# A tile's Gram matmuls placed in eighths among the matmuls of layers 1 and 2

### What does this kernel compute?

```python
e = jnp.stack([tbl_f[ids[:, f]] for f in range(26)], axis=1)  
sd = jnp.einsum('bfd,bd->bf', e, dense)
ss = jnp.einsum('bfd,bgd->bfg', e, e)
pairs = ss[:, iu, ju]                        # iu, ju = triu_indices(26, k=1)
z = jnp.concatenate([dense, sd, pairs], axis=1)
h = jnp.concatenate([z, dense], axis=1)      # 128 + 351 + 128
h = jnp.maximum(h @ W_top1 + b_top1, 0.0)    # 607 -> 512
h = jnp.maximum(h @ W_top2 + b_top2, 0.0)    # 512 -> 256
y = h @ W_top3                               # 256 -> 1
```

### What was edited?

The Gram of a tile is cut into eight parts of 16 matmuls (32 passes). In the loop, the first tile's eight parts stand among the matmuls of both halves of layer 1 of the previous block's second tile; the second tile's first four parts stand among those of the second half of layer 1 of the first tile, and its last four among those of its layer 2. The waits that a Gram needs come all together ahead of its first part. The first block is as before.

```diff
--- before.py
+++ after.py
@@ -341,20 +341,30 @@
                     last_mm = pe.transpose(tp[n % 2][:, j, :], src, ident[:, :])
                 last_mm.then_inc(turned, 1)
 
-            def gram(s, i, first):
+            def gram_ready(s, i, first):
                 pe.wait_ge(turned_copied, T * FILLS * s + FILLS * (i + 1))
                 if i == 0:
                     pe.wait_ge(looked_copied, PAIRS * s + PAIRS)
-                for h in range(2):
-                    if not (first and i == 0):
-
-                        pe.wait_ge(gram_copied_act if h == 0 else gram_copied, T * s + i)
-                    for g in range(HALF):
-                        for c in range(GS):
-                            items = eT[:, P * i + GT * c + HALF * h + g, 0:ITEMS]
-                            last_mm = pe.matmul(gm[h][SLOT * c:SLOT * c + ITEMS, g, 0:ITEMS], items, items,
-                                                start=True, stop=True)
+                if not (first and i == 0):
+
+                    pe.wait_ge(gram_copied_act, T * s + i)
+                    pe.wait_ge(gram_copied, T * s + i)
+
+            def gram_part(i, p):
+
+                h = p // 4
+                for g in range(HALF // 4 * (p % 4), HALF // 4 * (p % 4) + HALF // 4):
+                    for c in range(GS):
+                        items = eT[:, P * i + GT * c + HALF * h + g, 0:ITEMS]
+                        last_mm = pe.matmul(gm[h][SLOT * c:SLOT * c + ITEMS, g, 0:ITEMS], items, items,
+                                            start=True, stop=True)
+                if p % 4 == 3:
                     last_mm.then_inc(gram_done, 1)
+
+            def gram(s, i, first):
+                gram_ready(s, i, first)
+                for p in range(8):
+                    gram_part(i, p)
 
 
 
@@ -371,19 +381,25 @@
                     last_mm = pe.transpose(out[0:ZK, k, :], feats[i][:, ZK * k:ZK * k + ZK], ident[:, :])
                 last_mm.then_inc(mx_filled, 1)
 
-            def layer1(i, half, at, parity, feats_at):
+            def layer1(i, half, at, parity, feats_at, gram_of=None, parts=()):
+
                 out = fill(at, parity)
                 for j in range(2):
                     m = 2 * half + j
+                    if gram_of is not None and parts:
+                        gram_part(gram_of, parts[2 * j])
                     pe.matmul(out[:, j, :], w1s[:, P * m:P * m + P], dT[:, i, :], start=True, stop=False)
                     if half == 0 and j == 0:
                         pe.wait_ge(mx_copied, feats_at + 1)
                     for k in range(ZC):
+                        if k == 1 and gram_of is not None and parts:
+                            gram_part(gram_of, parts[2 * j + 1])
                         last_mm = pe.matmul(out[:, j, :], w1[:, k, P * m:P * m + P], featsT[:, k, :],
                                             start=False, stop=(k == ZC - 1))
                 last_mm.then_inc(mx_filled, 1)
 
-            def layer2(at, parity, h1a_at):
+            def layer2(at, parity, h1a_at, gram_of=None, parts=()):
+
                 out = fill(at, parity)
                 for m in range(M2):
                     for k in range(M1):
@@ -393,6 +409,8 @@
                             pe.wait_ge(mx_copied, h1a_at + 2)
                         last_mm = pe.matmul(out[:, m, :], w2[:, k, P * m:P * m + P], h1T[:, k, :],
                                             start=(k == 0), stop=(k == M1 - 1))
+                        if k % 2 == 1 and gram_of is not None and parts:
+                            gram_part(gram_of, parts[2 * m + k // 2])
                 last_mm.then_inc(mx_filled, 1)
 
             def layer3(at, parity, h2_at):
@@ -433,9 +451,9 @@
                         layer3(10 * s - 6, 0, 10 * s - 7)
                     if j == 1:
                         turn_feats(s - 1, 1, 10 * s - 5, 1)
-                gram(s, 0, False)
-                layer1(1, 0, 10 * s - 4, 0, 10 * s - 5)
-                layer1(1, 1, 10 * s - 3, 1, 10 * s - 5)
+                gram_ready(s, 0, False)
+                layer1(1, 0, 10 * s - 4, 0, 10 * s - 5, 0, range(0, 4))
+                layer1(1, 1, 10 * s - 3, 1, 10 * s - 5, 0, range(4, 8))
                 turn(s, 1, 0, False)
                 turn(s, 1, 1, False)
                 layer2(10 * s - 2, 0, 10 * s - 4)
@@ -445,9 +463,9 @@
                 turn(s, 1, 3, False)
                 layer1(0, 0, 10 * s + 1, 1, 10 * s - 1)
                 turn(s, 1, 4, False)
-                layer1(0, 1, 10 * s + 2, 0, 10 * s - 1)
-                gram(s, 1, False)
-                layer2(10 * s + 3, 1, 10 * s + 1)
+                gram_ready(s, 1, False)
+                layer1(0, 1, 10 * s + 2, 0, 10 * s - 1, 1, range(0, 4))
+                layer2(10 * s + 3, 1, 10 * s + 1, 1, range(4, 8))
 
             pe.wait_ge(ident_ok, 1)
             first_block()
```

### Where does the old version spend its time?

One profiled execution on the slowest core, in us unless ns is written; L12 is line 12 of the kernel. 1 busy time (PEld: TensorE's weight loads), 2 busy tenths in 40 slices (PEclk: granted clock), 3 DMA queues, 4 the chain that ended last, 5 costly groups with the idle time before them and its releaser, 6 DMA issues.

```text
span 400.8 us, 14744 instructions
## 1 busy us (share of the span) xinstructions
PE 348.9 (87%) x6528; PEld 334.6 (83%) x6528; DVE 268.0 (67%) x477; ACT 136.2 (34%) x291; POOL 249.7 (62%) x263
## 2 busy tenths in 40 slices
PE   0668645899798989999899989999999989999986
PEld 0558535799698989899889989898989979899986
DVE  4999449778393948768485939587676939490220
ACT  3244221233253234333352325223342325233442
POOL 5887777777767673777577774767477765710000
PEclk9999986999999999999999999999999999999998
DMA  7667553423243222423142323323232413200000
GB/s 234 212 187 248 150 163 80 108 70 96 58 106 87 73 79 59 105 68 96 49 113 76 93 64 84 88 79 79 61 110 61 105 52 93 79 20 0 0 0 2
DMA packets 20403, 35.95 MB, mean 90 GB/s; under 512 B 6589, under 2 KB 9277, under 8 KB 20380
## 3 DMA queue, kind: packets, MB, share of 16 engines
q1 hardware_dynamic: 12188, 18.86, 16.2%
q0 software_dynamic: 8192, 16.79, 15.7%
HBM read 35.62 MB, written 0.01 MB: 89 GB/s over the span
## 4 chain that ended last, share of the span: by engine, by line
PE 79%; DVE 11%; issue 3%; DMA 3%; ACT 2%; SPq 1%; DVEq 0%
PE lk L322 17%; PE lk L324 17%; PE gm L355 13%; PE mx L382 11%; DVE onehot L581 8%; PE mx L394 7%; PE tp L341 7%; PE mx L378 4%; DMA idb<-in_id_columns_dram 3%; DVE table_lo L563 3%; PE mx L402 2%; PE mx L371 2%; ACT eT L473 1%; ACT h2T L508 0%; DVE gram_i L596 0%
## 5 line engine op out<-in xcount | busy, mean ns | idle before, releaser
L298 POOL DMA_INDIRECT rows<-in_tbl_dram,ids_sb x256 | 248.9, 972 | 102.7 <-issue 73.9
L581 DVE TENSOR_SCALAR onehot<-idb,row_of 128x513 fp32r<-128x513 int32 x320 | 211.3, 739 | 39.9 <-PE lk L324 23.7
L322 PE MATMUL lk<-onehot,table_hi 128*128 128x256 f32 x640 | 162.1, 293 | 22.5 <-DVE table_lo L563 18.1
L324 PE MATMUL lk<-onehot,table_lo 128*128 128x256 f32 x640 | 156.9, 285 | 0.0
L322 PEld LDWEIGHTS lk<-onehot,table_hi 128*128 128x128 f32 x640 | 123.5, 193 | 23.2 <-issue 21.4
L324 PEld LDWEIGHTS lk<-onehot,table_lo 128*128 128x128 f32 x640 | 123.2, 192 | 0.0
L355 PE MATMUL gm<-eT 128*27 128x27 f32 x4096 | 54.8, 194 | 19.3 <-issue 8.1
L355 PEld LDWEIGHTS gm<-eT 128*27 128x27 f32 x4096 | 45.3, 105 | 29.7 <-issue 27.1
L588 DVE COPY gram_sb<-gm 128x432 f32<-128x432 f32 x16 | 14.4, 900 | 78.4 <-PE gm L355 78.4
L481 ACT ACTIVATE eT<-tp 128x512 f32<-128x512 f32 (+1 forms) x80 | 46.0, 596 | 60.9 <-PE tp L341 60.8
L382 PE MATMUL mx<-featsT,weights 117*128 117x128 f32 x384 | 56.1, 284 | 0.5 <-issue 0.3
(11 more groups left out here) (29 smaller groups left out, 121.4 us busy)
## 6 DMA issues: line engine op xcount, KB each, us to landing
idb<-in_id_columns_dram SPq DMA_DIRECT2D x40, 258.0 KB, 3.4
weights<-in_tbl_dram SPq DMA_DIRECT2D x10, 512.0 KB, 3.7
rows<-in_tbl_dram,ids_sb POOLq DMA_INDIRECT x256
dense_sb<-in_r_dense_features_dram SPq DMA_DIRECT2D x16, 64.0 KB, 2.0
weights<-in_W_top_dram SPq DMA_DIRECT2D x1, 702.0 KB
weights<-in_W_top_dram SPq DMA_DIRECT2D x1, 512.0 KB, 6.7
gram_i<-in_W_top_dram SPq DMA_DIRECT2D x1, 256.0 KB, 4.0
weights<-in_W_top_dram SPq DMA_DIRECT2D x1, 256.0 KB, 2.7
```

What stands on the lines that cost most here:

```text
L298: pool.indirect_dma_start(rows[t % T][:, x - NM, :], None, tables[f], bass.IndirectOffsetOnAxis(ids_sb[:, t, f:f + 1], 0)).then_inc(rows_i ...
L322: pe.matmul(lk[q % 2][:, h, :], table_hi[:, j, c, :], onehot[u][:, c, BS * h:BS * h + BS], start=(c == 0), stop=False)
L324: last_mm = pe.matmul(lk[q % 2][:, h, :], table_lo[:, j, c, :], onehot[u][:, c, BS * h:BS * h + BS], start=False, stop=(c == VC - 1))
L581: dve.tensor_scalar(onehot[u][:, c, 0:IDP * IDW], idb[n % 2][:, :, 0:IDW], row_of[:, c:c + 1], None, ALU.is_equal).then_inc(onehot_ok, 1)
```

### How long did it take before?

| | before |
|---|---|
| median of 3 executions | 400.0 us (399.93 to 400.1) |
| the profiled execution's own time | 402.9 us |
| its span in the trace | 400.8 us |
| mean granted TensorE clock | 0.978 of full |
| TensorE matmul busy | 348.9 us (87%) |
| TensorE weight load busy | 334.6 us (83%) |
| VectorE busy | 268.0 us (67%) |
| ScalarE busy | 136.2 us (34%) |
| GpSimd busy | 249.7 us (62%) |
| one block of the loop, 191.1 to 235.5 | 44.4 us, of which TensorE matmul is busy 42.5 us |
| in the chain that ended last | TensorE 79%, of it the Gram (L355) 13% |

### What happened to the run time?

New time over old: 1.047, so slower.

The kernel after takes 418.18 us (418.07 to 419.43), the kernel before 399.97 us (398.67 to 400.1): a ratio of 1.047, with a 95% interval of 1.0441 to 1.0499, 18.2 us more. The profiled execution of before was 402.9 us, 2.9 us above its median, so the two spans (400.8 and 415.9 us) differ by only 15.1 us.

What follows compares the result with a forecast made beforehand. TensorE was taken to bound the loop, busy in 42.5 of a block's 44.4 us. The terms 13 + 5 + 1 + 1 made about 20 us more; allowing for some overlap, 417 us was forecast, range 405 to 428.

Steps and rivals of the forecast that it cites:

- the changeovers: Between small and large matmuls around Gram parts: 0.3 us a round trip, seven more, so 2.1 us a tile.
- an overlap: Across the whole sum: some of the changeover may overlap, so 417 us was taken despite about 20 us of added terms.
- cutting the Grams up, less what is saved in supply: In the loop's 14 tiles: 2.1 us of size changes less 1.15 us saved, 0.95 us net a tile, 13 us.
- the second Gram's wait for the last quad, 7 blocks: Ahead of layer 1's second half: TensorE, there at 205.4, waits for the copy ending at 206.13; 0.75 us each, 5 us.
- the first Gram's late features, in the loop: First tile's Gram ends some 3 us later; features ready 3.2 us after its end, just when TensorE turns them; 1 us.
- the end of the kernel: features awaited: In the tail, the last Gram ends later by what stands between its parts, about 1 us.
- What is saved in supply: Per tile: one-piece Gram 4.1 us, short of instructions; eight parts of 32 among large matmuls about 2.85 us, saving 1.15 us.

### Why was the prediction right, and which of its terms were off?

It was right in the direction and in the time, 417 us forecast and 418.2 measured, and its main mechanisms are those that the runs found: the changeovers cost what it said, and the wait is where it said. That the time came out within 1.2 us is luck: two terms were too large and four too small, and they cancelled. It also took 3 us off its sum of 20 for an overlap that it didn't work out. The terms, in us, with what the two traces give, the steady step of a block being taken for all six blocks ahead of the last:

| what | forecast | measured |
|---|---|---|
| cutting the Grams up, less what is saved in supply | 13 | 6.7 |
| the second Gram's wait for the last quad, 7 blocks | 5 | 6.6 |
| more waits in front of the first Gram | 0 | 1.5 |
| the first Gram's late features, in the loop | 1 | 0 |
| the end of the kernel: features awaited | 1 | 2.2 |
| the end of the kernel: lower clock | 0 | 1.2 |
| sum | 20 | 18.2 |

**The main cause** of the 18.2 us is the placement, in two forms of nearly the same size: each Gram is cut up and pays seven more changeovers between small and large matmuls, 6.7 us net of what is saved, and the second tile's Gram waits ahead of work that used to cover its wait, 6.6 us. With only the first tile's Gram in eighths the kernel took 1.0% more than the kernel before (0.6 to 1.4%), with only the wait moved 1.4% more (0.7 to 2.2%). Neither alone is the 18 us; the last 4.9 are waits in front of the first Gram and the end of the kernel.

*Changeovers.* The prediction said that a round trip between a run of small passes and a run of large ones costs 0.3 us, 2.1 us a tile. In the last block, where nothing disturbs either kernel, the part with the lookups, the first Gram and layer 1 grew from 26.60 to 28.73 us; 0.24 us of that is waits in front, 1.9 us is the cutting, 0.27 us for each of seven round trips. So the price was right for eighths; with quarters the last block gave back only 0.19 us for each round trip fewer. A round of 32 small and four large passes takes 0.99 us wherever it stands. Not all of the cutting is changeover: about 1.6 us of the 6.7 are the idle time of 0.25 us ahead of the next block's first lookup, in six blocks. It stands in every kernel here that ends a block with a small part and in none that ends it with layer 2. The forecast didn't have it; whether the turn of the loop or the waits ahead of the lookup make it, no run shows.

*What is saved in supply.* This is the step that was mis-sized. The prediction held that a Gram in one piece is short of instructions and that eighths are not. It took the first 96 weight loads of the undisturbed start, 11.1 ns apart, for the pace that eighths would reach, and so a saving of 1.15 us a tile. With the gathers left out of the kernel before, a Gram in one piece took 2.36 us in place of 4.0, so 1.7 us a tile was to be had, and the loop's tiles got it: their net price is 0.3 us a tile in six blocks and, in the last, where no DMA runs during the Grams and there is nothing to save, 1.9 and 1.2 us. The 1.2 is lower because the last part runs while ScalarE still makes h2: TensorE's wait for that falls from 0.81 to 0.46 us. A pass at the undisturbed pace costs 8.9 ns (2.29 us from a Gram's first pass to the next large one in the last block, by 256). That the two effects stand against each other is shown by the pair without gathers: the old order fell from 401.7 to 385.7 us, the new one stayed at 418.7 us, and the change costs 33 us there instead of 18.

*The second Gram's wait.* Forecast 0.75 us in each of seven blocks; from the start of the last quad's transposes to the next work of TensorE it went from 0.44 to 1.39 us, 0.95 us each, 0.79 of it idle in the records. With that wait's place alone changed, and both Grams in one piece, the kernel took 408.3 us against 401.2 us, 1.4% more (0.7 to 2.2%, 3 to 9 us); in its loop 0.2 us of the 0.95 came back, since the Gram in one piece behind the wait ran faster. The term was put too low because the forecast let TensorE arrive at 205.4, where the next pass of the old order stands at 205.22.

*The first Gram's waits.* Not forecast. The Gram's idle time went from 0.80 us with three waits in front of it to 0.91 us with four and 1.00 us with five (1.04 in the last block), all ended by the same copy of ScalarE: about 0.1 us for each wait more, 1.5 us over seven blocks. In the loop this counts only where the Gram is cut: with four waits and the Gram in one piece the part of a block with the lookups and this Gram stayed at 28.26 us, and only in the last block did it grow by 0.11 us.

*The first Gram's late features.* Forecast to cost 1 us because they would be ready just when TensorE turns them; in the trace after, TensorE never waits for them in the loop, though the margin is small: the last of them is written by 202.20 and TensorE turns them at 202.49. With only the first tile's Gram in eighths the part of a block behind that Gram, from layer 2 of the previous tile to the next block's first lookups, kept its 16.15 us.

*The end.* The forecast saw that the last Gram ends later but counted only what stands between its parts. In the old order the whole of layer 2 ran while VectorE copied, transposed and gathered the last features, and the features were there when TensorE came; in the new one that work starts after layer 2, and TensorE stands idle for 2.03 us. Behind that idle time its granted clock is 1.2 GHz, half: 0.50 from 402.5 to 408.5 us, so that the rows of six passes of layer 1 are 1.49 instead of 0.83 us long. The profile after, by windows (busy us and instructions of TensorE's matmuls and weight loads, VectorE, ScalarE and GpSimd, then the clock, the DMA engines' share and GB/s):

```profile
400.50:402.50 2.00, 0.05 (x1) 0.00 (x0) 1.87 (x9) 0.17 (x1) 0.00 (x0) 0.98 0.00 0
402.50:404.50 2.00, 1.76 (x7) 1.50 (x7) 0.00 (x0) 0.49 (x1) 0.00 (x0) 0.50 0.00 0
404.50:406.50 2.00, 2.00 (x11) 2.00 (x11) 0.00 (x0) 0.00 (x0) 0.00 (x0) 0.50 0.04 8
406.50:408.50 2.00, 2.00 (x11) 2.00 (x11) 0.00 (x0) 0.62 (x2) 0.00 (x0) 0.50 0.00 0
```

The kernel before has a shorter fall there (0.76, 0.50, 0.89 in three windows of 2 us from 389), and the kernel with only the second Gram's waits moved has none, with nearly the same idle times. From the turn of the last features to layer 2 the kernel after took 7.43 us, the kernel before 6.23, and the one with the waits moved 4.60. So the 1.2 us holds for the two profiled executions. The two other kernels that wait for the last features, the one in quarters (2.29 us idle) and the one after without gathers (2.03), took 7.37 and 6.98 us; the two others that don't, the one with only the first Gram in eighths and the one before without gathers, 4.60 and 4.59. The fall thus came in all three profiles with that idle time and in one of four without it. How much of the 1.2 us belongs to the change is open, and if the kernel before mostly runs without a fall, its share is nearer 2.8 us.

*What stays open.* The table takes the same step for all six blocks, but in the two traces the loop's first block takes the same time (46.29 and 46.24 us), and from the second block on they differ by 17.0 us; so that the table adds up to 18.2 is in part chance. Whether the change gains something in the first block was not tested. Nor is it shown what holds the Grams up with the gathers, late instructions or something else. Cutting the Grams into quarters was to take 16 us off the new order and left 416.5 us. Parts of 64 passes already run into gaps in the loop (0.96 in place of 0.74 us), although on average 72 passes in 1.76 us are fewer than the kernel before sustained (256 in 4.1 us), and layer 2 met its wait for h1, which the eighths had covered. Why 64 in a row are too many and 32 are not wasn't tried.

### What carries over to other kernels?

Cutting a run of small matmuls up and mixing it among large ones paid for every change of size, here 0.27 us a round trip, and won back only what the run lost to gaps, here 1.7 us a tile; look for that loss as gaps called issue in the weight loads, and compare a stretch with DMA traffic with one without. When work is cut up and moved ahead of other work, list every wait that it takes along: it is paid when the work that used to stand in front of it now stands behind. Ask what now stands last in an iteration, and in the last iteration what covers the other engines' work after the piece that moved.

### What did the runs show of the hardware?

A run of 128x27 matmuls in four column groups, each with its own weight load, issues at 8.9 ns a pass when undisturbed and at 15.7 ns with the indirect gathers running, in the same loop; large passes show no such gaps, at 0.11 us each. The gathers alone are enough: the first tile's Gram at 191.4 us runs beside them with the DMA engines 16% busy, the second tile's at 207.1 with 37%, and both take about 4 us. Whether the id columns that SyncE loads in 258 KB pieces would do it too isn't shown: with the gathers left out they stay, but from the loop's second block on practically none of them moves during a Gram (0.00 or 0.01 of the DMA engines busy).

Each further wait ahead of the first tile's Gram, behind the one that comes true last, left TensorE idle for about 0.1 us more (0.80, 0.91 and 1.00 us with three, four and five waits).

After TensorE stood idle for 2.03 us at the end its granted clock was half for 6 us, with matmuls back to back in that time. The Trainium skill, "TensorE: Matmul & The Clock Gate", section "What's actually happening", says that the clock is set by how busy the array has been lately; the rows agree in that a fall came in all three profiles with over 2 us of idle time at the end, while the kernel before has one with no idle time over 0.81 us there, and the kernel with the wait alone moved, with idle times like those, shows none.
